# Splitting the tree's weights beside the first group's front layers instead of in the loading stage

### What does this kernel compute?

```python
h = _L0_tok_ref(x, ...)                        # depthwise convolution over 5 taps, norm, PReLU
h = h + _L0_attn_ref(_layernorm(h), ...)       # attention without a softmax
h = h + _L0_ffn_ref(_layernorm(h), ...)        # 8 experts, the top 2 of a token
h = h + _L1_attn_ref(_layernorm(h), ...)
h = h + _L1_ffn_ref(_layernorm(h), ...)        # 8 experts, the top 2 of a token
h = h + _L2_attn_ref(_layernorm(h), ...)       # 8 gated heads
h = h + _L2_ffn_ref(_layernorm(h), ...)        # the tree, below
h = h + _L3_attn_ref(_layernorm(h), ...)
h = h + _L3_ffn_ref(_layernorm(h), ...)        # product-key memory, 8 heads

def _L2_ffn_ref(x, w1s, b1s, w2s, b2s):
    ...
    for _ in range(DEPTH + 1):                 # DEPTH = 7
        all_nodes.append(current)
        score = jnp.einsum('td,td->t', flat_x, w1s[current]) + b1s[current]
        all_logits.append(score)
        choice = ((jnp.sign(score) + 1.0) / 2.0).astype(jnp.int32)
        current = current * 2 + choice + 1
    logits = jnp.stack(all_logits, axis=1)
    path_weights = jax.nn.gelu(jnp.abs(logits), approximate=False)
    out = jnp.zeros((T, OUTPUT_WIDTH), dtype=x.dtype)
    for i in range(DEPTH + 1):
        nodes_i = all_nodes[i]
        t_i = jnp.einsum('td,tdo->to', flat_x, w2s[nodes_i]) + b2s[nodes_i]
        out = out + t_i * path_weights[:, i][:, None]
    return out.reshape(B, S, OUTPUT_WIDTH)
```

### What was edited?

The loop over the eight pieces leaves `load_weights` and becomes a set of step programs, `tree_weights`, with planned times 12 us apart. The first group's call of `group` takes it as a second stream, and merges the two streams by planned time. The staging buffers move to the start of the shared room, SyncE issues all the tree's transfers, and ScalarE issues the one of `packed`. The arithmetic on the pieces stays as it was.

```diff
-def load_weights(nc, m, pack, wide, tree_w2):
...
+def load_weights(nc, m, pack, wide):
...
             sp.dma_start(stage_wide, wide).then_inc(wide_loaded, 16)
-            sp.dma_start(m.packed[:], pack).then_inc(loaded, 16)
             sp.dma_start(m.window.rearrange("p b k -> p (b k)"), m.dram["win"][0]).then_inc(m.window_loaded, 16)
-            for i in range(pieces):
-                if i >= buffers:
-                    sp.wait_ge(low, i - buffers + 2)
-                    load_piece(sp, i, 1)
-                load_piece(sp, i, 0)
 
         @block.scalar
         def _(a):
-            for i in range(buffers):
-                load_piece(a, i, 1)
+            a.dma_start(m.packed[:], pack).then_inc(loaded, 16)
             a.wait_ge(wide_loaded, 16)
             a.activation(m.wide_weights[:, 0, :], stage_wide, ACT.Copy, scale=WSCALE).then_inc(high, 1)
...
             v.wait_ge(cleared, 9)
-            v.wait_ge(low, pieces + 1)
+            v.wait_ge(low, 1)
+
+
+def tree_weights(nc, m, g):
+
+    high, low, ready, own = (m.sem("tree_weights_" + x) for x in ("high", "low", "differences", "dve"))
+    buffers = 4
+    piece_loaded = [m.sem(f"tree_weights_loaded_{i}") for i in range(buffers)]
+    stage = m.shared[:, 0:buffers * WPIECE * F].rearrange("p (k n f) -> p k n f", k=buffers, f=F)
+    pieces = 2 ** (TREE_DEPTH + 1) // WPIECE
+
+    def sync(sp):
+        for i in range(pieces):
+            yield 12 * i
+            if i >= buffers:
+                sp.wait_ge(low, i - buffers + 1)
+            for half in range(2):
+                sp.dma_start(stage[half * F:(half + 1) * F, i % buffers],
+                             m.dram["tree_w2"][:, i * WPIECE:(i + 1) * WPIECE, :]).then_inc(piece_loaded[i % buffers], 16)
+
+    def tensor(pe):
+        yield 0
+
+    def scalar(a):
+        for i in range(pieces):
+            yield 12 * i
+            if i == 0:
+                a.wait_ge(piece_loaded[0], 32)
+            else:
+                a.wait_ge(ready, i)
+            a.activation(m.tree_w[:, i * WPIECE:(i + 1) * WPIECE, 0:F], stage[:, i % buffers], ACT.Copy,
+                         scale=WSCALE).then_inc(high, 1)
+
+    def vector(v):
+        link = chain_of(v, own)
+        for i in range(pieces):
+            at = slice(i * WPIECE, (i + 1) * WPIECE)
+            if i:
+
+                yield 12 * i
+                v.wait_ge(piece_loaded[i % buffers], 32 * (i // buffers + 1))
+                turns = i.bit_length()
+                for turn in range(turns):
+                    inner = RUN * 2 ** (turns - 1 - turn)
+                    by = stage[:, i % buffers].rearrange("p (a k n) f -> p a k (n f)", k=2, n=inner)
+                    ins = v.tensor_tensor(by[:, :, 1], by[:, :, 1], by[:, :, 0], ALU.subtract)
+                    if turn < turns - 1:
+                        link(ins)
+                ins.then_inc(ready, 1)
+            yield 12 * i + 6
+            v.wait_ge(high, i + 1)
+            v.scalar_tensor_tensor(m.tree_w[:, at, F:2 * F], stage[:, i % buffers], WSCALE, m.tree_w[:, at, 0:F],
+                                   ALU.mult, ALU.subtract).then_inc(low, 1)
+
+    return Programs(tensor, scalar, vector, sync)
...
+WEIGHTS = ((0, tree_weights),)
...
-def group(nc, front, back):
+def group(nc, front, back, by_order=True):
...
             for start, layer in layers:
-                yield from part(layer)(eng)
+                for due in part(layer)(eng):
+                    yield start + due
         streams = {"f": stream(front), "b": stream(back)}
+        if not by_order:
+            for _ in in_order(*streams.values()):
+                pass
+            return
...
-            for start, layer in front:
+            for start, layer in back + front:
...
-            group(nc, layers(FRONT, 0), [])
+            group(nc, layers(FRONT, 0), layers(WEIGHTS, 0), by_order=False)
```

More of the change, by code:

```diff
@@ L916, in layer2_attention @@
     return Programs(tensor, scalar, vector, sync)
-def load_weights(nc, m, pack, wide, tree_w2):
[L926 to L937, removed]
+def load_weights(nc, m, pack, wide):
+    loaded, wide_loaded, cleared, high, low = (m.sem("weights_" + x) for x in ("packed", "wide", "constants", "high", "low"))
+    stage_wide = m.shared[:, 0:sum(split_columns().values())]
     with nc.Block() as block:
@@ L942, in _ @@
             sp.dma_start(stage_wide, wide).then_inc(wide_loaded, 16)
-            sp.dma_start(m.packed[:], pack).then_inc(loaded, 16)
             sp.dma_start(m.window.rearrange("p b k -> p (b k)"), m.dram["win"][0]).then_inc(m.window_loaded, 16)
-            for i in range(pieces):
-                if i >= buffers:
-                    sp.wait_ge(low, i - buffers + 2)
-                    load_piece(sp, i, 1)
-                load_piece(sp, i, 0)
         @block.scalar
         def _(a):
-            for i in range(buffers):
-                load_piece(a, i, 1)
+            a.dma_start(m.packed[:], pack).then_inc(loaded, 16)
             a.wait_ge(wide_loaded, 16)
             a.activation(m.wide_weights[:, 0, :], stage_wide, ACT.Copy, scale=WSCALE).then_inc(high, 1)
[L957 to L963, removed]
         @block.vector
         def _(v):
-            link = chain_of(v, own)
             v.memset(m.front_stream.nT[F:FB, :], 1.0)
@@ L984, in _ @@
                 v.tensor_tensor(m.b2[which][:, 1, :], m.w[f"m{which}_b2"], m.b2[which][:, 0, :], ALU.subtract).then_inc(cleared, 1)
[L985 to L1000, removed]
@@ L2119, in audio_tower @@
         m.sem = sem
-        m.dram = {"win": win, "table": table, "head": head}
+        m.dram = {"win": win, "table": table, "head": head, "tree_w2": tree_w2}
         m.ps = ctx.enter_context(nc.psum_tensor("ps", [128, BANKS, 512], F32))
@@ L2169, in audio_tower @@
                 sems_of = loading
-                load_weights(nc, m, pack, wide, tree_w2)
+                load_weights(nc, m, pack, wide)
                 nc.all_engine_barrier(sems_to_clear=used())
```

### Where does the old version spend its time?

How to read it: one execution, slowest core, us unless ns; L and a number is a source line. 1 busy time by engine, 2 the same in 40 slices (tenths; PEclk the granted TensorE clock), 3 DMA queues, 4 the chain that set the end, 5 groups by cost and what they waited for, 6 DMA issues and landing times. The chain is left out here.

```text
span 4447.6 us, 54233 instructions
## 1 busy us (share of the span) xinstructions
PE 4012.9 (90%) x18144; PEld 2224.1 (50%) x18144; DVE 3169.0 (71%) x8796; ACT 2189.7 (49%) x3717; POOL 127.7 (3%) x268
## 2 busy tenths in 40 slices
PE   0679879798897984799999999999999999999998
PEld 0455556555555553355555455555455554455554
DVE  5366766767576664677787787777777777777776
ACT  2234343543444421455655555555555555555654
POOL 0000000000000000000000000000000000000000
PEclk9979878898897987799999999999999999999999
DMA  4000000000000000000000000000000000000000
GB/s 115 0 7 7 1 7 1 7 1 7 7 1 7 1 7 3 26 22 5 24 5 4 24 5 5 23 5 3 24 5 5 23 4 5 24 4 5 24 5 12
DMA packets 23345, 51.79 MB, mean 12 GB/s; under 512 B 10880, under 2 KB 19328, under 8 KB 20608
## 3 DMA queue, kind: packets, MB, share of 16 engines
q1 hardware_dynamic: 22720, 45.87, 3.4%
q10 hardware_dynamic: 320, 2.10, 0.2%
HBM read 46.91 MB, written 1.05 MB: 11 GB/s over the span
## 5 line engine op out<-in xcount | busy, mean ns | idle before, releaser
L1629 PE MATMUL ps<-wts,table 128*128 128x512 f32 x4096 | 1929.7, 594 | 0.0
L1703 ACT ACTIVATE exps<-ps,shift 128x1024 f32<-128x1024 f32 x1024 | 1140.1, 1114 | 1085.2 <-PE ps L1615 1085.2
L1748 DVE SCALAR_TENSOR_TENSOR wts<-ps,exps 128x1024 f32<-128x1024 f32 x1024 | 1253.9, 1224 | 544.9 <-issue 192.5
L1629 PEld LDWEIGHTS ps<-wts,table 128*128 128x128 f32 x4096 | 781.1, 191 | 643.5 <-issue 493.7
L1615 PE MATMUL ps<-mixes,sel 128*128 128x512 f16 x2048 | 616.0, 383 | 27.1 <-issue 14.4
L1078 PE MATMUL ps<-path,tree_w 128*128 128x512 f16 x2040 | 484.4, 387 | 17.9 <-DVE path L1263 16.8
L1615 PEld LDWEIGHTS ps<-mixes,sel 128*128 128x128 f16 x2048 | 185.7, 100 | 354.7 <-issue 312.6
L1078 PEld LDWEIGHTS ps<-path,tree_w 128*128 128x128 f16 x2040 | 198.9, 100 | 252.1 <-issue 20.4
L1257 DVE TENSOR_TENSOR path<-path,turn 128x2048 f16<-128x2048 f16 x224 | 267.8, 1222 | 44.0 <-PE ps L1078 40.2
L614 DVE TENSOR_TENSOR room<-room,ps 128x512 f32<-128x512 f32 x96 | 66.1, 688 | 152.1 <-PE ps L503 152.0
L1725 POOL COPY x<-input_all 128x512 f16<-128x512 f16 x66 | 40.3, 611 | 3785.4 <-PE ps L1569 1793.8
(11 more groups left out here) (276 smaller groups left out, 4876.5 us busy)
## 6 DMA issues: line engine op xcount, KB each, us to landing
table<-table_dram SPq DMA_DIRECT2D x9, 2048.0 KB, 7.8
front<-head_dram SPq DMA_DIRECT2D x66, 128.0 KB, 2.1
path<-tree_w_dram SPq DMA_DIRECT2D x12, 512.0 KB, 6.9
room<-win_dram SPq DMA_DIRECT2D x9, 640.0 KB, 4.0
path<-tree_w_dram ACTq DMA_DIRECT2D x4, 512.0 KB, 19.7
path<-wide_dram SPq DMA_DIRECT2D x1, 1920.0 KB, 11.9
packed<-pack_dram SPq DMA_DIRECT2D x1, 1774.0 KB, 21.9
wo<-head_dram SPq DMA_DIRECT2D x64, 16.0 KB, 2.0
```

Of the source, the lines that this page charges most:

```text
L1629: pe.matmul(m.ps[:, 4 + u % 2, :], m.table[:, table, c * 128:(c + 1) * 128], m.wts[:, (u * CHUNKS + c) % RING, :], start=c == 0, stop=c == ...
L1703: a.activation(m.exps[:, at, :].rearrange("p k t -> p (k t)"), m.ps[:, at, :].rearrange("p k t -> p (k t)"), ACT.Exp, bias=m.shift[:, 0:1] ...
L1748: v.scalar_tensor_tensor(flat(m.wts[:, at, :]), flat(m.ps[:, sums, :]), 0.0, flat(m.exps[:, sums, :]), ALU.is_ge, ALU.mult).then_inc(s["we ...
```

### How long did it take before?

| | |
|---|---|
| median of three runs | 4474.49 us (4453.47 to 4475.43) |
| the profiled execution's own time, its span | 4449.38 us, 4447.6 us |
| TensorE (PE) busy | 4012.9 us, 90% of the span |
| VectorE (DVE) busy | 3169.0 us, 71% |
| ScalarE (ACT) busy | 2189.7 us, 49% |
| mean granted TensorE clock | 0.936 of full speed |

### What did the forecast say?

The prediction took the start as bound by the tree's VectorE and ScalarE chain, with TensorE idle until 87.07 us. 62 us less and 22 more gave 40 gained: 4474.5 - 40 = 4435 us, between 4410 and 4457.

### Faster or slower?

Faster: a run takes 1.4% less time than it did.

The changed kernel took 4399.67 us (median of four runs, 4396.04 to 4416.84), beside 4469.89 us for the kernel before. The ratio is 0.9862, 95% interval 0.9832 to 0.9892: about 62 us faster by this comparison, 48 to 75 us by its interval. The profiled execution took 4398.33 us, with a span of 4396.3 us.

The account below looks back on a forecast made before the run.

Parts of the forecast that it names:

- the range: Whole kernel: between 4410 and 4457 us around 4435; chance 0.82 of faster by over 0.5%, 0.15 within 0.5%, 0.03 slower.
- the sum of the start: Loading stage and first group's front layers: 62 us less, 22 us more, 40 us gained.
- What comes off the start: Loading stage before the barrier: front layers start near 25 us instead of 87, 62 us less.
- a few microseconds: End of the small constants, about 24.4 us: perhaps this much earlier, since 8 MB of transfers no longer compete.
- What comes back: First group's front layers: some 22 us of the tree's 54 us of steps lands on the path.
- the 40%: First group's front layers: estimated share of the tree's 54 us of VectorE and ScalarE work that lands on the path.
- The way to a slower kernel: Front layers: all 54 us on the chain plus a microsecond's wait at 16 steps, 70 us back, about 4482; slower 0.03.
- the base: Whole kernel before the change: 4474.5 us, from which the 40 us gain was subtracted.

### Why the range missed, though the sum of the start held

**The main cause of the gain.** The split of the tree's weights is a chain in which VectorE and ScalarE wait for each other and TensorE has nothing to do. Before, it stood alone between the constants and the barrier; now it runs inside the first group's front layers, whose engines have idle time. The front layers begin at 22.4 us and not at 87.1, 64.6 us earlier, and are 19.9 us longer: 44.7 us. With the same steps all put ahead of the front layers the kernel took 0.9993 of the time before (0.9970 to 1.0016), so the gain is the overlap, and not the lighter loading stage, which gives 1 to 3 us. Three comparisons of the changed kernel with the one before gave ratios of 0.9862, 0.9907 and 0.9888; weighted by their intervals that is 0.9888, within 0.0017 at 95%: 50 us, 42 to 57, which holds the 44.7 us. The 62 us of the first comparison are in part the draw of four runs on each side.

**What comes off the start.** The prediction took off 62 us, since everything between the last constant and the barrier was the tree's. Right: 64.6 us. The constants end 3.0 us earlier as well, at 21.4 us: the transfer of `packed`, on which they had waited, took 11.9 us from issue to landing and not 21.9. The prediction had allowed for "a few microseconds" here and had left them out of its sum.

**What comes back.** The prediction put 40% of 54 us of steps, 22 us, on the front chain, for steps that stand in front of a chain step in an engine's written order and for the landing of the first piece. Right in size, 19.9 us, and in kind, though the 40% was an estimate without a row behind it, and that it came within 2 us is partly luck. The first piece's landing and its two steps cost 5.1 us, and three subtractions between a norm's variance and its reciprocal 3.3 us, when the root was long ready. With the same steps moved into places where the engines wait for TensorE, the front layers took 171.9 us, as without the tree: nothing came back, so the engines do not slow each other here. The Trainium skill says the rule behind such steps, on the page "TensorE: Matmul & The Clock Gate", section "Architectural detail: the array is 16× 32×32, not 1× 128×128": ScalarE and VectorE are strictly first in, first out. The trace agrees, with the root done at 88.9 us and the reciprocal begun at 92.2.

**The way to a slower kernel.** All 54 us on the path and a microsecond of waiting at each of 16 steps would have brought back 70 us. It was 19.9: VectorE's wait for ScalarE in front of the low halves fell from 22.6 to 4.4 us instead of growing, as steps of the front layers fill it.

**The step that failed: the base and the range.** The forecast was 4474.5 us less 40, between 4410 and 4457. The 40 us were nearly right, 44.7; the mis-sized term is the 4474.5 us, the median of three runs, though the profiled run of the same kernel stood at 4449.4. Over 46 further runs the kernel before has a median of 4460.4 us, from 4440.7 to 4490.5: the base was 14 us too high. The range was laid about that base and reached 25 us below the forecast. The changed kernel's 16 runs have a median of 4407.3 us, from 4396.0 to 4430.2, and the four runs against which the prediction stood gave 4399.7. So of the 35 us between 4435 and 4399.7, 14 are the base, 5 the sum (44.7 for 40), 8 which four runs they were (4407.3 for 4399.7), and the other 8 remain: 4460.4 - 44.7 = 4415.7 is above 4407.3. Most of that is the clock: by their mean clocks the changed kernel's runs spent 581 us on average at the lower of TensorE's two clock levels, those of the kernel before 596, and a microsecond there goes with 0.46 us of time, which makes 7 us. Runs with equal time at the lower clock are 45.1 us apart, as the start says. Whether the change brings less time at the lower clock, or the draw of runs, was not shown; the changed kernel's three profiled executions, at mean clocks of 0.937, 0.934 and 0.933, stand on both sides of the two of the kernel before, both at 0.936.

**What the spread is.** The runs of one kernel follow the mean granted TensorE clock, 4440.7 us at 0.939 and about 4490 at 0.927, with the same instructions. In the traces it is the loop over the groups that varies: one turn of the changed kernel took 187 us with a clock of 0.72 in its first 40 us, another, of the kernel with the moved steps, 198 us with 0.54. Of the engine's two levels, 1.2 and 2.4 GHz, the second has nearly all of its 40 us at the lower one. The clock also took back most of what moving the tree's steps into the engines' waits won. That kernel's front layers are 20 us shorter than the changed kernel's, and with equal time at the lower clock it is 18 us faster; over ten runs it is only 3 to 5 us faster, at a mean clock of 0.9308, with 609 us at the lower clock for the changed kernel's 581. The cause of its lower clock stays open.

### What carries over to other kernels?

Preparation that is a chain of its own and leaves the main engine idle belongs beside the first stage that does not need its result; its price there is not its busy time, but the steps that stand in an engine's order ahead of something that is already ready. It is read from the timeline: filler steps of 7.4 us in a wait of 7.7 us for another engine cost nothing, and one of 3.7 us in a wait of 0.3 us cost 3.3. And when a median of three and the profiled run of the same kernel are 25 us apart, neither is the base: take the middle of what is known, and let the range reach at least that spread to either side. Here that would have been 4462 less 40, 4397 to 4447, which holds the measured time; this is said with the result known. Two kernels whose time follows the clock are best compared at equal time at the lower clock: that gave 45.1 us within 1.1, where the first comparison gave 62 within 13.

### What did the runs show of the hardware?

The mean granted TensorE clock of one unchanged kernel on one core went from 0.927 to 0.939 between executions, and its time from 4490.5 to 4440.7 us. Eleven of these runs, on one chip, have both ends of that range. Among the runs of one kernel a microsecond more at the lower of the two clock levels went with 0.46 us of time. Turns of the same loop, with the same instructions, came out at 187, 191, 195 or 198 us, once at 201. Gains under 20 us ahead of such a loop are seen in the trace long before they are seen in the time.
